# Three clears of the query banks instead of nine at the start of an attention kernel

## Chip, cores and metric

The kernel runs on one core of a Trainium2 chip. The metric is the device time of one execution in microseconds; the median of three executions of the kernel before is 211.36 us. Engines are named as in the profile: PE is TensorE's matmul side and PEld its weight loads, DVE is VectorE, ACT is ScalarE, POOL is GpSimd, SP issues DMAs.

## The reference

Two sequences of 1024 rows with 256 channels go through a star-shaped attention with 16 heads of 64. Each position looks at four keys: its two neighbours, itself, and one conditioning vector that is the same for the whole sequence.

```python
q  = (x @ WQ_w + WQ_b).reshape(Bx, Lx, nh, d)
k  = (x @ WK_w + WK_b).reshape(Bx, Lx, nh, d)
ak = (ax @ WK_w + WK_b).reshape(Bx, 1, nh, d)
av = (ax @ WV_w + WV_b).reshape(Bx, 1, nh, d)
pad_k   = jnp.pad(k, ((0, 0), (1, 1), (0, 0), (0, 0)))
k_shift = jnp.stack([pad_k[:, t:Lx + t] for t in range(3)], axis=3)
K = concat([ak, k_shift]);  V = concat([av, k_shift])
scores = einsum('blhd,blhjd->blhj', q, K) / sqrt(d)
alphas = softmax(scores)
att    = einsum('blhj,blhjd->blhd', alphas, V)
return x + att.reshape(Bx, Lx, nh * d) @ WO_w + WO_b
```

## The kernel before

The 2048 rows are cut into 16 tiles of 128 rows. Every engine has one instruction stream written out by hand, and semaphores alone set the order between the streams; nothing is scheduled by a program. A float32 product is made of three matmuls (`three`, lines 596 to 598) on a high and a low part of each operand: high by high, low by high, high by low. ACT makes the high parts, DVE or POOL the low ones.

The eight PSUM banks are named `bank` in the trace. Three of them (`q_ps`) take the queries, two the keys (`k_ps`), two the transposed attention rows and odd setup work (`at_ps`), one the output. A query bank is never started afresh by its matmuls. ACT writes the bias into it (`seed_q`, line 323), and every query matmul then adds to what is there. For this the banks have to be in the state that a matmul with `start=True` leaves, so PE's stream begins with clears: matmuls of zeros by zeros over the whole bank, taken round robin over the three banks. `zeros` is a part of `at_hi` that POOL fills first (line 245), which is why the trace names the clears `bank<-at_hi`.

```python
pe.wait_ge(s_zeros, 1)
for n in range(CLEARS):
    ins = pe.matmul(q_ps[n % NQ][:, :], zeros[:, 0:P], zeros, start=True, stop=True)
ins.then_inc(s_clear, 1)
key_first()
```

ACT waits for `s_clear` once, ahead of its first `seed_q`. After the clears PE's stream goes on as follows. `key_first` waits for the small constants (`s_col`) and for the first half of the key weights (`s_wk[0]`), and begins with `cond_columns(wk_raw, 0)`: eight full-precision matmuls with two columns each (line 652), shown as sixteen in the trace. It then waits for `s_wkhi`, the high part of the weights, which ACT makes (line 357) after the high part of the first inputs (line 354). Twelve matmuls of 512 columns follow (lines 611, 616, 621), and a second `cond_columns`. Behind `key_first` come the keys of tile 1, the queries of tile 0, and `make_a`, which folds the conditioning key into the query weights.

SP issues nearly all DMAs in one row. The weights and inputs are issued at the start. Then SP waits for the keys of tile 0 and of tile 1 (`s_ksb`), sends the row-shifted copies of the keys (lines 201 to 213), and only behind those the load of the output weights `wo` (line 219). From tile to tile the loop of PE takes a query, a key block, the transposes and the projection of different tiles in turn, so that the engines work on neighbouring tiles at the same time.

Of the kernel before, what the change touches and what calls it, by code (L numbers as in the profile page):

```python
# [12 lines left out]
def program(nc, x, xt, cols, wq, wqt, bq, wk, bk, wv, wo, bo, out):  # L13
# [9 lines left out]
    CENTRE = 1  # L23
    RING = 4
    HALF = 512
    CLEARS = 9
    SCALE = float(D) ** -0.5
    SA = B * H
    GROUP = 4
# [24 lines left out]
    with ExitStack() as ctx:  # L54
# [539 lines left out]
        def _(pe):  # L594
# [128 lines left out]
# [3 lines that stand above are left out]
# [72 lines left out]
```

## Time and profile before

| what | value |
|---|---|
| executions | 209.39, 211.36, 213.41 us; median 211.36 us |
| profiled execution, its own time | 213.19 us |
| its span, first to last instruction | 211.4 us |
| mean granted TensorE clock | 0.935 of full speed |
| PE busy | 192.2 us (91%) |

The span is what the rows below add up to; 1.8 us of the profiled execution lie around it. The granted clock is given as a share of 2.4 GHz, so 0.50 is 1.2 GHz. Times in rows are in us from the first instruction, durations named "mean" or "min/median/max" in ns.

### The profile page before, as it was taken

To read this page: it belongs to the slowest core of one execution; us is meant where nothing else is said; L and a number is where in the kernel's file an instruction comes from. 1 tells how busy PE (TensorE), PEld (TensorE's weight loads), DVE (VectorE), ACT (ScalarE), POOL (GpSimd) and SP (SyncE) were. 2 spreads that over 40 slices of the span, in tenths; PEclk is the share of its full clock that TensorE was granted. 3 is DMA by queue.
4 is the path that set the end of the run, shared out by engine and by line. 5 is a ranking of instruction groups with operands and counts; after the bars stand their busy time and mean duration, and the time that the engine had idled before them with its cause. 6 is when DMAs were issued, how large, how long until landed. Compare 5 with 4: busy or idle time off the path is not lost.

```text
span 211.4 us, 3567 instructions
## 1 busy us (share of the span) xinstructions
PE 192.2 (91%) x1156; PEld 173.2 (82%) x1156; DVE 166.0 (79%) x205; ACT 136.7 (65%) x423; POOL 144.7 (68%) x62
## 2 busy tenths in 40 slices
PE   7499959988999999999999999999999969777585
PEld 6488539887879999989898989899999969667474
DVE  0354666698915989999989899998989899999720
ACT  2536164283574959786868788695959596684830
POOL 1460184918646597999897979998797979995000
PEclk9769995875799999999999999999999999996999
DMA  6966699975054524670737072537435252000000
GB/s 213 385 200 191 191 247 266 260 181 157 3 157 142 145 78 126 199 203 26 222 103 222 5 225 59 169 89 233 131 95 172 56 150 74 25 5 21 25 25 28
DMA packets 15110, 29.09 MB, mean 138 GB/s; under 512 B 2706, under 2 KB 9363, under 8 KB 15092
## 3 DMA queue, kind: packets, MB, share of 16 engines
q1 hardware_dynamic: 14672, 28.59, 46.8%
q10 hardware_dynamic: 420, 0.28, 0.4%
q8 instruction: 9, 0.15, 0.3%
q14 instruction: 9, 0.07, 0.1%
HBM read 9.99 MB, written 2.10 MB: 57 GB/s over the span
## 4 chain that ended last, share of the span: by engine, by line
PE 63%; DVE 14%; DMA 10%; ACT 6%; SPq 3%; issue 3%; ACTq 0%; DVEq 0%
PE bank L596 17%; PE bank L598 16%; PE bank L597 16%; DVE bank L525 6%; PE bank L702 5%; DVE qk L482 4%; DMA keys<-keys 4%; DMA xt_raw<-in_xt 3%; DMA wo_raw<-in_wo 3%; PE bank L719 2%; ACT weighted L337 2%; DVE at_lo L488 2%; PE bank L685 2%; PE bank L742 1%; PE bank L611 1%
## 5 line engine op out<-in xcount | busy, mean ns | idle before, releaser
L284 POOL TENSOR_TENSOR weighted<-keys,alpha 128x2176 f32<-128x2176 f32 x15 | 59.5, 3968 | 7.0 <-DVE alpha L553 6.7
L337 ACT ACTIVATE weighted<-keys,alpha 128x64 f32<-128x64 f32 x226 | 58.8, 344 | 0.1
L482 DVE TENSOR_TENSOR qk<-bank,keys 128x1152 f32<-128x1152 f32 (+1 forms) x45 | 53.1, 1219 | 6.2 <-PE bank L598 4.5
L525 DVE TENSOR_REDUCE bank<-qk 128x48 f32<-128x3072 f32 x16 | 53.6, 3351 | 0.1
L291 POOL TENSOR_TENSOR weighted<-weighted 128x1024 f32<-128x1024 f32 x15 | 36.0, 2399 | 21.3 <-ACT weighted L337 21.1
L596 PE MATMUL bank<-wo_hi,at_hi 128*128 128x256 f32 x128 | 37.9, 296 | 8.6 <-ACT bank L443 8.6
L596 PE MATMUL bank<-wq_hi,xt_hi 128*128 128x384 f32 (+3 forms) x98 | 37.6, 384 | 0.6 <-ACT bank L323 0.5
L287 POOL TENSOR_TENSOR weighted<-weighted 128x1024 f32<-128x1024 f32 x15 | 36.8, 2451 | 1.2
L598 PE MATMUL bank<-wo_lo,at_hi 128*128 128x256 f32 x128 | 36.1, 282 | 0.0
L597 PE MATMUL bank<-wo_hi,at_lo 128*128 128x256 f32 x128 | 36.0, 282 | 0.0
L598 PE MATMUL bank<-wq_lo,xt_hi 128*128 128x384 f32 (+3 forms) x98 | 33.7, 344 | 0.0
L597 PE MATMUL bank<-wq_hi,xt_lo 128*128 128x384 f32 (+3 forms) x98 | 33.7, 344 | 0.0
L596 PEld LDWEIGHTS bank<-wo_hi,at_hi 128*128 128x128 f32 x128 | 24.3, 190 | 11.2 <-issue 10.8
L323 ACT ACTIVATE bank<-bias 128x384 f32<-128x384 f32 (+2 forms) x48 | 22.2, 463 | 13.5 <-DVE alpha L553 9.1
L597 PEld LDWEIGHTS bank<-wo_hi,at_lo 128*128 128x128 f32 x128 | 24.4, 191 | 0.4
L596 PE MATMUL bank<-wk_hi,xt_hi 128*128 128x512 f32 x60 | 24.5, 409 | 0.0
L598 PEld LDWEIGHTS bank<-wo_lo,at_hi 128*128 128x128 f32 x128 | 24.3, 190 | 0.0
L598 PE MATMUL bank<-wk_lo,xt_hi 128*128 128x512 f32 x60 | 24.1, 402 | 0.0
L488 DVE TENSOR_TENSOR at_lo<-bank,at_hi 128x512 fp32r<-128x512 f32 x32 | 21.8, 683 | 2.8 <-ACT at_hi L348 1.8
L597 PE MATMUL bank<-wk_hi,xt_lo 128*128 128x512 f32 x60 | 23.9, 398 | 0.0
L315 ACT ACTIVATE keys<-bank 128x512 f32<-128x512 f32 x32 | 18.8, 594 | 7.6 <-PE bank L598 4.3
L596 PEld LDWEIGHTS bank<-wq_hi,xt_hi 128*128 128x128 f32 x98 | 20.1, 205 | 3.0 <-ACT bank L323 1.7
(86 smaller groups left out, 283.9 us busy)
## 6 DMA issues: line engine op xcount, KB each, us to landing
keys<-keys SPq DMA_DIRECT2D x32, 448.0 KB, 4.4
x_raw<-in_x SPq DMA_DIRECT2D x4, 512.0 KB, 4.0
out<-y SPq DMA_DIRECT2D x16, 128.0 KB, 2.5
keys<-keys SPq DMA_DIRECT2D x32, 60.0 KB, 4.3
xt_raw<-in_xt SPq DMA_DIRECT2D x3, 512.0 KB, 7.9
keys<-in_wqt SPq DMA_DIRECT2D x1, 1028.0 KB, 10.6
weighted<-in_wk SPq DMA_DIRECT2D x2, 512.0 KB, 4.2
weighted<-in_wq SPq DMA_DIRECT2D x2, 512.0 KB, 6.7
```

What stands on the lines that cost most here:

```text
L284: pool.tensor_tensor(now.rearrange("p (h d) -> p h d", d=D), of.rearrange("p (h d) -> p h d", d=D), a, ALU.mult).then_inc(s_wm, 1)
L287: pool.tensor_tensor(weighted[:, t % 2, 0, :], weighted[:, t % 2, 0, :], weighted[:, t % 2, 1, :], ALU.add).then_inc(s_w01, 1)
L291: pool.tensor_tensor(weighted[:, t % 2, 0, :], weighted[:, t % 2, 0, :], weighted[:, t % 2, 2, :], ALU.add).then_inc(s_att, 1)
L315: act.activation(keys[:, j % RING, CENTRE, n * HALF:(n + 1) * HALF], k_ps[n][:, :], ACT.Copy).then_inc(s_ksb, 1)
L323: act.activation(q_ps[n][:, 0:c1 - c0], bias[:, c0:c1], ACT.Copy).then_inc(s_qbias, 1)
L337: ins = act.activation(weighted[:, t % 2, 2, c0:c0 + D], keys[:, t % RING, 2, c0:c0 + D], ACT.Copy, scale=alpha[:, t % 2, S0 + k:S0 + k + 1])
L482: dve.tensor_tensor(qk[:, :, c0:c1], q, keys[:, t % RING, :, c0:c1], ALU.mult).then_inc(s_qk, 1)
L488: dve.tensor_tensor(at_lo[:, t % 2, half, :], at_ps[n][:, :].rearrange("p (k t) -> p k t", t=P), at_hi[:, t % 2, half, :].bitcast(F32), AL ...
L525: dve.tensor_reduce(s[:, 1:, :], qk[:, :, :].rearrange("p s (h d) -> p s h d", d=D), AX_X, ALU.add).then_inc(s_score, 1)
L596: pe.matmul(out_ap, hi, w_hi, start=first, stop=False, skip_group_check=True)
L597: pe.matmul(out_ap, lo, w_hi, start=False, stop=False, skip_group_check=True)
L598: return pe.matmul(out_ap, hi, w_lo, start=False, stop=last, skip_group_check=True)
```

## The change

One constant: the loop of clears runs three times instead of nine, so each of the three query banks is cleared once instead of three times.

```diff
-    CLEARS = 9
+    CLEARS = 3
```

On PE this is one row at the head of the stream; the row above it is the jump into PE's part of the program, the rows below it are `cond_columns` and the first key matmuls.

```order
 L593 UNCONDITIONAL_BRANCH
-L725 MATMUL bank<-at_hi 128x512 x9
+L725 MATMUL bank<-at_hi 128x512 x3
 L652 MATMUL bank<-col,weighted 128x2 x8
 L611 MATMUL bank<-wk_hi,xt_hi 128x512 x2
```

Six matmuls are gone and nothing else moved: the streams of DVE, ACT, POOL and SP are the same in both kernels.

## Rows read from the trace of the kernel before

**Rows 1.** Chain of work that ended last, start: start us, us, what

```profile
1.17 6.58 DMA xt_raw<-in_xt
7.77 0.63 ACT xt_hi L354
8.40 0.95 ACT wk_hi L357
9.40 1.22 PE bank L611 x2
10.62 0.85 PE bank L616 x2
...
14.99 0.60 ACT keys L315
15.61 0.62 SPq L207
...
21.98 6.41 DMA wo_raw<-in_wo
```

**Rows 2.** PE in order of time: start, us, line [idle before <-releaser]

```profile
1.31 3.64 PE L725 MATMUL bank<-at_hi 128*128 128x512 f32 x9 [1.31 <-POOL at_hi L245]
4.79 1.84 PE L652 MATMUL bank<-col,weighted 128*128 128x2 f32 x16
9.40 1.22 PE L611 MATMUL bank<-wk_hi,xt_hi 128*128 128x512 f32 x2 [2.77 <-ACT wk_hi L357]
...
12.98 1.74 PE L621 MATMUL bank<-wk_lo,xt_hi 128*128 128x512 f32 x4
14.55 1.84 PE L652 MATMUL bank<-col,weighted 128*128 128x2 f32 x16
...
16.80 0.40 PE L598 MATMUL bank<-wk_lo,xt_hi 128*128 128x512 f32 x1
17.04 0.40 PE L596 MATMUL bank<-wk_hi,xt_hi 128*128 128x512 f32 x1
```

**Rows 3.** ACT in order of time: the first seed of a query bank

```profile
16.42 0.50 ACT L323 ACTIVATE bank<-bias 128x384 f32<-128x384 f32 x1
```

**Rows 4.** DMA issues: KB each, median us from issue to landing

```profile
weighted<-in_wk SPq DMA_DIRECT2D x2, 512.0 KB, 4.2
...
col<-in_cols ACTq DMA_DIRECT2D x1, 14.0 KB, 3.7
```

**Rows 5.** All engines in order of time: the issues of these two loads

```profile
0.73 0.40 ACTq L296 DMA_DIRECT2D col<-in_cols  x1
...
0.74 0.86 SPq L184 DMA_DIRECT2D weighted<-in_wk  x2
```

**Rows 6.** Lines 725 and 611 alone: duration ns min/median/max, first and last start

```profile
L725 PEld LDWEIGHTS bank<-at_hi x9: 187/334/338, 1.3 to 4.3; 128*128 128x128 f32 x9
L725 PE MATMUL bank<-at_hi x9: 390/632/796, 1.3 to 4.6; 128*128 128x512 f32 x9
...
L611 PE MATMUL bank<-wk_hi,xt_hi x4: 628/628/795, 9.4 to 11.7; 128*128 128x512 f32 x4
```

**Rows 7.** Stretches: length, PE busy (x), granted clock, DMA share, GB/s

```profile
6.00:8.00 2.00, 0.63 (x6) 0.89 0.98 372
8.00:10.00 2.00, 0.60 (x2) 0.50 1.00 405
...
12.00:14.00 2.00, 2.00 (x6) 0.50 0.83 266
14.00:16.00 2.00, 2.00 (x17) 0.90 0.00 0
16.00:18.00 2.00, 2.00 (x12) 1.00 0.31 76
...
52.00:54.00 2.00, 2.00 (x11) 0.50 0.00 0
...
68.00:70.00 2.00, 2.00 (x20) 1.00 0.00 0
```

**Rows 8.** Chain, two groups of eight float32 transposes of line 702

```profile
52.26 1.71 PE bank L702 x8
...
68.93 0.87 PE bank L702 x8
```

**Rows 9.** DVE in order of time: the low part of the key weights

```profile
9.66 2.35 DVE L461 TENSOR_TENSOR wk_lo<-weighted,wk_hi 128x1024 fp32r<-128x1024 f32 x2
```

## Prediction

> **What bounds the kernel now.** I read the chain of work that ended last from its start, because the change touches only the first microseconds. The reader should see that PE is not in it until 9.40 us [rows 1]. The chain begins with the load of the first inputs, which takes 6.58 us, goes on to ACT's high part of the inputs (7.77) and of the key weights (8.40), and reaches PE only with the first key matmul at 9.40. From there it runs through the key matmuls, ACT's copy of the keys, SP's row of DMA issues from 15.61 on and the load of the output weights at 21.98. The start of the kernel therefore hangs on a load, and the clears are no part of that.
>
> Next I read PE alone [rows 2]. The nine clears begin at 1.31, when POOL has filled the zeros, and take 3.64 us to 4.95. The sixteen small matmuls of the first `cond_columns` follow at 4.79 (ends are modelled, so the two overlap) and end at 6.63. Then PE is idle for 2.77 us, and the row names ACT's weights of line 357 as what ends it. So whatever the clears cost, there are 2.77 us of waiting behind them before anything on the chain begins.
>
> Last I read the granted clock, since matmuls of zeros also keep PE active. It is 1.00 when the stretch at 6 us begins, falls inside that stretch, while PE is idle after 6.63, and is 0.50 from 8 us until it rises inside the stretch from 14 us [rows 7]. The rows from before the first recorded change of the clock can't be read as full speed: the clears themselves take 632 ns in the median with weight loads of 334 ns, and the key matmuls of the same width, which lie at 0.50, take 628 ns. Only the last clears are short (390 ns, weight load 187) [rows 6]. So the array really starts at 1.2 GHz and goes up near the end of the clears.
>
> **The change, part by part.** It removes six matmuls of 512 columns. At 1.2 GHz such a matmul takes 0.85 / 2 = 0.43 us from one to the next (the key matmuls of line 616) [rows 1]; all nine at that pace would be 3.8 us against the 3.64 seen, so the pace fits the row. Three clears then end near 1.31 + 3 x 0.43 = 2.6 us instead of 4.95. PE's work falls by about 2.3 us. On the path this is worth nothing: the cover is the wait up to 9.40. If that cover were gone, the cut would be worth up to 2.3 us.
>
> What follows the clears hardly moves either. `cond_columns` needs the constants, issued at 0.73 with 3.7 us to landing, so at 4.4 [rows 4, 5], and the first half of the key weights, which is one of two loads with a median landing of 4.2 us. Its first weight load therefore can't come before about 4.4, and its first matmul was at 4.79. The gain in its start is 0 to 0.4 us, and PE waits longer afterwards. I take 0.
>
> The signal to ACT that the banks are clear comes 2.3 us earlier. ACT's first seed runs at 16.42 [rows 3], more than 11 us after the clears, in either kernel. This is 0, and no other engine waits for the clears.
>
> The one thing that can cost is the clock. With 1.3 us of clears instead of 3.64 the rise near 4.2 may not come, and then `cond_columns` runs at 1.2 GHz. No row shows it there, so I bound it from both sides. At the lower end its sixteen matmuls stay at 1.84 us, as at full clock [rows 2], and the end stays near 6.6. The nearest row above is the float32 transposes of line 702, eight of which take 1.71 us at a granted 0.50 and 0.87 at 1.00 [rows 7, 8], a factor of 1.97. With it `cond_columns` takes 1.84 x 1.97 = 3.6 us. From a start at 4.4 to 4.8 it ends at 8.0 to 8.4, still 1.0 us ahead of 9.40. The upper end, if each took as long as a 512-column matmul at the low clock, is 16 x 0.43 = 6.9 us, an end at 11.5 and a loss of 2.1 us. I take the middle case, since it is the same kind of float32 weight-bound matmul: cost 0.
>
> From 9.40 on, the clock is 0.50 in the kernel before as well [rows 7]. The nine clears raised it, and it was lost again before the first matmul on the chain. What PE does from 9.40 to the rise in the stretch from 14 us is the same in both kernels, so I expect the rise at the same place.
>
> The Trainium skill speaks against this change: in "TensorE: Matmul & The Clock Gate", Part 1, it says that the throttled state is the default and that activity releases the throttle. By that rule the clears are a warm-up, and a shorter one leaves the array slow. The trace agrees with the rule and shows where the effect ends: the raised clock serves `cond_columns`, which has slack, and is gone when the keys begin [rows 7]. By the rule alone, with keys that found the array warm, the sum would be that of the first rival below; by the rows it is zero.
>
> The sum against the profiled execution is 213.19 + 0 + 0 + 0 = 213.2 us, between the ends of -0.4 and +2.1. That execution lies 1.8 us above the median of the three runs, near the slowest of them, so I set the forecast to the median: **211.4 us**.
>
> **The rivals.** First, slower: the warm-up does reach the key matmuls in ordinary executions. The profiled one is a single sample, and the runs differ by 4 us from lowest to highest, so the clock may fall later in others, or the inputs may land earlier. The place is the twelve key matmuls from 9.40 to 14.5. At full clock they are spaced 17.04 - 16.80 = 0.24 us [rows 2] instead of 0.43, but the last two need the low part of the weights, which DVE ends at 12.01 [rows 9]. So they end at 12.6 at the earliest, against 14.47, and the loss is up to 1.9 us, which SP's row behind the keys passes on: 213.3 us. It decides from the point at which the clock in the kernel before is still 1.00 at 9.40. Against it: the trace has 0.50 from before 8 us on, over a microsecond earlier, and the median duration of line 611 is that of the low clock [rows 6, 7].
>
> Second, slower: the rise that came inside the stretch from 14 us comes some microseconds later, because PE was less active early. Then the second `cond_columns` (14.55, 1.84 us) doubles, and the keys of tile 1 are 1.8 us late. SP waits for them before it loads the output weights. That gives about 213.2 us. Against it: from 9.40 to 14.5 PE is busy without a gap in both kernels, and the clock had been at 0.50 before.
>
> Third, faster: the stretched `cond_columns` makes PE active until 8.4 instead of 6.6, the wait before the keys shrinks to 1 us, and the clock rises earlier than in the stretch from 14 us. With a rise near 11 us the last eight key matmuls save 8 x (0.43 - 0.24) = 1.5 us, for 209.9 us. Against it: the same small matmuls let the clock fall after 6.63 although it was up [rows 2, 7].
>
> Fourth, the change doesn't do what it says. Three clears over three banks leave each with one `start=True` matmul, the order shows no other difference, and I see no way for the time to depend on a second clear. It would be 211.4 us again.
>
> **How the numbers follow.** The forecast has a chance of 0.74, the first rival 0.10, the second 0.07, the third 0.07, and the fourth, which gives the same time as the forecast, 0.02. The runs of the kernel before spread from 209.4 to 213.4, and the median of a few runs of the changed kernel can fall anywhere in the inner part of that. The rivals lie at 209.9 and at 213.2 to 213.3, inside the same spread; with the upper bound of the unknown cost (2.1 us) on top of the median the high end would be 213.5. I take 209.0 to 213.7. About 2% is what a measurement of this kernel can tell from no change, that is below 207.1 or above 215.6. No single rival reaches either; only one of them together with an unlucky draw does. So faster 0.03, same 0.92, slower 0.05.
>
> **What would show it.** In the profile of the changed kernel line 725 should have three matmuls that end near 2.6 us. The first matmul of line 652 should start at 4.4 to 4.8, and the sixteen should take 1.8 to 3.7 us and end before 8.5. The idle time ahead of line 611 should be 1.0 us or more and still be ended by ACT's line 357. The first seed of ACT should stay near 16.4, the chain should begin with the load of the inputs, and the granted clock should be 0.50 at 9.40 and rise near 14 us. I am wrong if line 611 waits for PE's own earlier work, if its matmuls start later than ACT's weights allow, or if the clock rises at a clearly different place and SP's load of the output weights moves with it.

## The result and the profile after

The changed kernel took 215.05 us (median of 4 executions, 214.07 to 215.66), the kernel before beside it 211.91 us (4 executions, 209.39 to 213.41). The ratio is 1.017 [1.009, 1.025]: slower, and by less than a clear 2%. The forecast of 211.4 us and its range up to 213.7 both missed.

Four executions are few here. Over all runs of the study the kernel before was executed 181 times, between 208.5 and 217.2 us, with a median of 213.02; the changed kernel 32 times, with a median of 214.69. The difference is **+1.66 us [0.85, 2.22]**, that is 0.8%. The ratios given below count only executions within 1.5% of the fastest of their kernel (by those alone nine clears have a median of 212.2 us and three of 214.1, much the same difference), so medians of all executions, with 95% intervals of their difference to 213.02, stand beside them, and the text goes by these medians.

The 3.65 us between forecast and result therefore have, to rounding, three parts. The three executions that the forecast stood on were 1.66 us low (213.02 - 211.36). The change costs 1.66 us. The four executions of the changed kernel were 0.36 us high.

The profiled execution took 214.07 us with a span of 212.2. First PE in order of time (start, us, line, idle time before and what ended it), against [rows 2]:

```profile
1.31 1.65 PE L725 MATMUL bank<-at_hi 128*128 128x512 f32 x3 [1.31 <-POOL at_hi L245]
4.37 3.57 PE L652 MATMUL bank<-col,weighted 128*128 128x2 f32 x16 [1.41 <-DMA col<-in_cols]
9.84 1.22 PE L611 MATMUL bank<-wk_hi,xt_hi 128*128 128x512 f32 x2 [1.90 <-ACT wk_hi L357]
```

The small matmuls lost the raised clock (3.57 us against 1.84) and still end 1.90 us ahead of the first key matmul, which waits for ACT as before. The start of the chain of work that ended last, against [rows 1]:

```profile
1.17 7.02 DMA xt_raw<-in_xt
8.21 0.63 ACT xt_hi L354
...
21.87 3.74 DMA wo_raw<-in_wo
...
31.40 10.43 DMA keys<-keys
42.02 3.50 DVE qk L482 x3
45.54 3.37 DVE bank L525
```

The same stretch of the chain of the kernel before:

```profile
32.54 8.71 DMA keys<-keys
41.44 3.50 DVE qk L482 x3
44.96 3.37 DVE bank L525
```

The reader sees three things. The chain starts 0.44 us later, because this load took 7.02 us instead of 6.58; nothing of the change lies ahead of it. At the issue of the copy that tile 1 waits for (line 201, one row of keys) the changed kernel is nevertheless 1.14 us ahead, at 31.40 instead of 32.54. That copy then takes 10.43 us instead of 8.71, and so tile 1's products begin at 42.02 instead of 41.44, its reduce at 45.54 instead of 44.96. What is lost up to here is lost in this transfer. It lands behind two large loads that SP issued before it. DMA issues of the changed kernel from 26.5 to 32 us (KB, us from issue to landing):

```profile
weighted<-in_wv SPq DMA_DIRECT2D x1, 1024.0 KB, 12.3
x_raw<-in_x SPq DMA_DIRECT2D x1, 512.0 KB, 14.3
...
keys<-keys SPq DMA_DIRECT2D x1, 4.0 KB, 10.4
```

Kernel before, from 28.4 to 33 us:

```profile
weighted<-in_wv SPq DMA_DIRECT2D x1, 1024.0 KB, 10.0
x_raw<-in_x SPq DMA_DIRECT2D x1, 512.0 KB, 11.7
...
keys<-keys SPq DMA_DIRECT2D x1, 4.0 KB, 8.7
```

In all traces of the study the row lands 0.2 to 0.4 us behind the load of x. Later on the two kernels keep step. DVE's reduces of tiles 4 and 15, changed kernel:

```profile
81.70 3.35 DVE L525 TENSOR_REDUCE bank<-qk 128x48 f32<-128x3072 f32 x1
...
189.24 3.35 DVE L525 TENSOR_REDUCE bank<-qk 128x48 f32<-128x3072 f32 x1
```

Kernel before:

```profile
80.94 3.35 DVE L525 TENSOR_REDUCE bank<-qk 128x48 f32<-128x3072 f32 x1
...
188.49 3.35 DVE L525 TENSOR_REDUCE bank<-qk 128x48 f32<-128x3072 f32 x1
```

From tile 4 to tile 15 both take 107.5 us, and the difference stays at 0.75 us. Whatever decides between them has done so by 80 us.

What did move is in a line of the DMA view that the prediction did not use: the queue that carries instructions. Changed kernel, DMA view of the stretch from 34 to 38 us (queue: packets, MB, share of 16 engines):

```profile
DMA packets 686, 1.35 MB, mean 338 GB/s; under 512 B 41, under 2 KB 466, under 8 KB 685
q8 instruction: 1, 0.02, 1.7%
```

Kernel before, from 20 to 24 us:

```profile
DMA packets 562, 0.73 MB, mean 182 GB/s; under 512 B 110, under 2 KB 482, under 8 KB 561
q8 instruction: 1, 0.02, 1.5%
```

One packet of 16 KB starts at 21.96 us in the kernel before and at 35.13 us in the changed one. Only PE's stream differs between the kernels, so I take it for the next part of PE's program. The stretches around the two packets differ as well: length, PE busy (count), granted clock, DMA share, GB/s. Kernel before:

```profile
20.00:22.00 2.00, 2.00 (x14) 1.00 0.58 173
22.00:24.00 2.00, 2.00 (x10) 1.00 0.57 192
```

Changed kernel:

```profile
34.00:36.00 2.00, 2.00 (x13) 1.00 0.96 308
36.00:38.00 2.00, 1.55 (x7) 1.00 1.06 368
```

The early packet meets DMA engines that are little more than half busy, the late one full ones, while they carry the loads of the value weights and of x and the copies of the keys behind them.

### The profile page after: what moved, and what is told of

Same layout as the page of the kernel before. It is cut to its first block, busy times and chain, and to the rows that moved or that the text cites. A ratio compares the mean times of both kernels' runs of the same rounds, so it can differ in the third digit from the quotient of the medians.

```text
span 212.2 us, 3555 instructions
## 1 busy us (share of the span) xinstructions
PE 190.4 (90%) x1150; PEld 170.6 (80%) x1150; DVE 165.5 (78%) x205; ACT 136.5 (64%) x423; POOL 144.5 (68%) x62
## 4 chain that ended last, share of the span: by engine, by line
PE 65%; DVE 14%; DMA 10%; ACT 6%; issue 3%; SPq 1%; ACTq 0%; DVEq 0%
PE bank L596 17%; PE bank L598 17%; PE bank L597 17%; DVE bank L525 6%; PE bank L702 5%; DMA keys<-keys 5%; DVE qk L482 4%; DMA xt_raw<-in_xt 3%; PE bank L719 2%; ACT weighted L337 2%; DVE at_lo L488 2%; DMA wo_raw<-in_wo 2%; PE bank L685 2%; PE bank L742 1%; PE bank L611 1%
## 5 line engine op out<-in xcount | busy, mean ns | idle before, releaser
L596 PE MATMUL bank<-wq_hi,xt_hi 128*128 128x384 f32 (+3 forms) x98 | 36.6, 373 | 2.8 <-ACT bank L323 2.6
L597 PE MATMUL bank<-wq_hi,xt_lo 128*128 128x384 f32 (+3 forms) x98 | 32.6, 332 | 0.0
L598 PE MATMUL bank<-wq_lo,xt_hi 128*128 128x384 f32 (+3 forms) x98 | 32.5, 332 | 0.0
L596 PEld LDWEIGHTS bank<-wq_hi,xt_hi 128*128 128x128 f32 x98 | 19.1, 195 | 5.4 <-ACT bank L323 4.3
```

The costliest lines, as they stand in the source:

```text
L596: pe.matmul(out_ap, hi, w_hi, start=first, stop=False, skip_group_check=True)
L597: pe.matmul(out_ap, lo, w_hi, start=False, stop=False, skip_group_check=True)
L598: return pe.matmul(out_ap, hi, w_lo, start=False, stop=last, skip_group_check=True)
```

## The experiments

Three theories were tested. **Clock:** fewer clears warm PE less, and the keys or what follows run slower. **Position:** the clears matter only as instructions; with fewer of them PE's next instructions are fetched later, at a bad time. **Wait:** the late events make PE wait for the value weights near 39 us, and the clock falls at another place. A fourth possibility, that the first result was a draw, is weighed by the repeats.

The table collects what the texts below use: PE's matmuls as the profile counts them (each has a weight load, so two instructions), start of the instruction packet in us, start of tile 1's reduce in us, median of all executions of that kernel, and its difference to the nine clears. Where a kernel ran more than once, packet and reduce are those of each trace, in order.

| kernel | matmuls | packet | reduce, tile 1 | median us (n) | difference |
|---|---|---|---|---|---|
| nine clears | 1156 | 21.96, 21.40, 22.27 | 44.96, 44.11, 45.96 | 213.02 (181) | |
| three clears | 1150 | 35.13, 35.53, 34.67, 35.53 | 45.54, 46.50, 45.76, 46.96 | 214.69 (32) | +1.66 [0.85, 2.22] |
| three + 6 tiny | 1156 | 22.01, 21.25 | 44.99, 44.97 | 212.70 (24) | -0.33 [-0.77, 0.94] |
| nine, 3 blocks cut | 1150 | 27.83 | 45.81 | 215.18 (12) | +2.16 [1.08, 2.56] |
| three, two in full float32 | 1152 | 21.47 | 44.00 | 213.39 (12) | +0.37 [-0.86, 1.67] |
| six clears | 1153 | 21.62 | 46.25 | 213.25 (10) | +0.23 [-0.71, 1.44] |
| eighteen clears | 1165 | 19.63, 21.34 | 41.02, 43.00 | 211.39 (24) | -1.64 [-2.77, -0.79] |

### Both kernels again: `c9_again`, `c3_again`, `c9_third`, `c3_third`, `c3_fourth`

The two kernels unchanged.

> The kernel before, unchanged, with nine clears: a control for the scatter between executions and a second trace of the same kernel. Warm-up theory (the six clears change the granted clock in the first 60 us) and scatter theory (the 3 us between the two kernels are a draw from executions that differ by some microseconds whatever the clears do): both expect the same as before, 0.995 to 1.005. The trace tells them apart in another way: the warm-up theory needs the clock's first rises and falls at about the same moments as in the first trace (up near 4.2, down near 7.6, up near 14.4 us), the scatter theory lets them lie up to some microseconds apart.

> The changed kernel again, three clears. Warm-up theory: slower again by 1.0 to 2.5% (2 to 5 us), in every round. Scatter theory: 0.995 to 1.005, with executions on both sides of before.

> The kernel before once more, for another draw of the clock. In the two traces of nine clears the clock rose for good at 14.39 and 13.23 us after the first instruction, in the two of three clears at 15.37 and 14.77. First-rise theory (the clears shift, on the average, the moment at which the clock rises for the key matmuls, and the copies of the keys and all DMAs behind them follow): below 14.5 us again, and the reduce of tile 1 starts before 45.2 us (44.96 and 44.10 so far; 45.54 and 46.50 with three clears). Scatter theory: anywhere from 12.8 to 16.2, with no difference between the kernels. Time 0.995 to 1.005 of before.

> The changed kernel once more. First-rise theory: rise after 14.5 us, the keys of tile 0 copied after 15.8 us, SP waiting for the keys of tile 1 (its line 201 after 20.4 us), reduce of tile 1 after 45.2 us; 1.005 to 1.02 of before. Scatter theory: rise anywhere from 12.8 to 16.2, time 0.995 to 1.005.

> The changed kernel, on the same chip as the three kernels below. In three traces of three clears the DMA that fetches PE's next instructions (queue q8, 16 KB) came at 34.7 to 35.5 us, in all seven traces of kernels with six or more matmuls of zeros at 18 to 22.3 us. Position theory (what counts is where the end of a fetched block of PE's instructions falls in the program, six matmuls further on here): 34 to 36 us again, the wait before the transposes of line 668 under 1.3 us, no fall of the clock at 30 to 33 us, but one at 40 to 43 that lasts 13.7 us; 1.003 to 1.015 of before in the median of all executions. Activity theory (the six matmuls count by what they do to the clock before 10 us): the same time, but no reason for the fetch.

Nine clears gave 213.14 us (ratio to the kernel before 0.998 [0.989, 1.006]) and 212.79 (1.002 [0.997, 1.007]). Three clears gave 214.30 (1.014 [1.006, 1.023]), 213.23 (1.002 [0.997, 1.007]) and 214.81 (1.007 [1.003, 1.012]). The effect is there, but smaller than the first 3.1 us, and one of three repeats could not tell it from nothing. The clock rose at 13.2 to 15.6 us with nine clears and at 13.0 to 15.8 with three, which speaks against the clock theory for the warm-up as the cause. Nor is the clock lower on the whole: the mean granted clock is 0.954 over the 32 executions of three clears and 0.948 over the 177 of nine for which it is on record, and among those between 0.945 and 0.955 the medians are 215.1 and 212.1 us.

### More clears, and warm-up at other places: `c18`, `c18_again`, `c6`, `c3_late4`, `behind6`, `c18_split`

```diff
-    CLEARS = 9
+    CLEARS = 18          # c18, c18_again; 6 in c6
...
# c3_late4: three clears, and behind the first cond_columns(wk_raw, 0)
+   for _ in range(4):
+       pe.matmul(at_ps[1][:, :], zeros[:, 0:P], zeros, start=True, stop=True)
...
# behind6: this loop with CLEARS = 6, moved from the start to behind the first cond_columns(wk_raw, 0)
+   for n in range(CLEARS):
+       ins = pe.matmul(q_ps[n % NQ][:, :], zeros[:, 0:P], zeros, start=True, stop=True)
+   ins.then_inc(s_clear, 1)
...
# c18_split: eighteen, and between the halves of cond_columns(wv_raw, ...)
+   for _ in range(5):
+       pe.matmul(out_ps[:, :], zeros[:, 0:P], zeros, start=True, stop=True)
```

> Eighteen clears instead of nine: by the measured 0.43 us each at 1.2 GHz up to 4.2 us and 0.23 after, they end near 6.9 us, the first cond_columns near 8.7 us, still ahead of the first key matmul at 9.4. Warm-up theory: as fast as before or faster, up to 2 us (0.99 to 1.00), because the clock is kept up for longer ahead of the keys. Scatter theory: 0.995 to 1.005. If a clear cost its own time, it would be slower by 2 us.

> Eighteen clears again, the version with the lowest median so far (211.0 us against 212.9 of before and 214.7 of three). If this is no draw: 210.3 to 212.0 us, the keys of tile 0 copied before 14.5 us instead of 15.3 to 16.0. If it was one: 212.3 to 213.5 us.

> Six clears, which end near 3.9 us. If early clears matter by their amount, in between: 1.003 to 1.010 of before. If what matters is that nine clears bring the clock up at about 4 us in some executions, six do not reach that and are like three: 1.005 to 1.02. Scatter theory: 0.995 to 1.005.

> Three clears at the start and four further matmuls of zeros of the same width, into a bank that is not yet in use, behind the first cond_columns, where PE waits for ACT's weights (nearly from 7.9 to 9.8 us in the changed kernel). Warm-up theory: PE is active without a gap into the keys, so the clock rises 1 to 2 us earlier than near 15 us, and the time comes back to that of before or better (0.985 to 1.00 of before). Scatter theory: 0.995 to 1.005. If activity ahead of the keys does not matter but only the early clears do, as slow as three clears, 1.01 to 1.025.

> Six clears, all moved behind the first cond_columns, so that PE idles until about 4.4 us and then works without a gap into the key matmuls; no clear ahead of that. First-rise theory: what counts is PE's activity right ahead of the keys, so the clock rises at 11 to 14 us and the time is that of before or up to 1.5% better (0.985 to 1.00). If the early clears count: like three clears or worse, 1.01 to 1.03. If the six, at 0.43 us each, run into the keys (7.9 + 2.6 = 10.5 against 9.8), up to 0.7 us of the gain is lost.

> Eighteen clears, and five more matmuls of zeros of 512 columns between the two halves of the cond_columns of the value weights (line 749), into the output bank that is not yet in use. In every trace so far the clock fell a little after these thirty-two matmuls of two columns, at 40 to 46 us, and stayed at 0.50 for 3.4 to 13.7 us. If the small matmuls count as no work, the break keeps the clock up there: no fall before 50 us, the time from the reduce of tile 2 to that of tile 3 is 14.1 us instead of 15.9, and the median is 208 to 210 us, below the 211.0 of eighteen clears and the 212.9 of before. If not, 210.5 to 212.5.

Eighteen clears gave 211.01 us (ratio 1.000 [0.996, 1.005]) and 211.54 (0.984 [0.980, 0.989]); together they lie 1.64 us below nine clears. PE of `c18` in order of time:

```profile
1.31 6.53 PE L725 MATMUL bank<-at_hi 128*128 128x512 f32 x18 [1.31 <-POOL at_hi L245]
7.68 1.84 PE L652 MATMUL bank<-col,weighted 128*128 128x2 f32 x16
9.38 0.71 PE L611 MATMUL bank<-wk_hi,xt_hi 128*128 128x512 f32 x2
```

Here PE has no gap ahead of the keys, and the first two key matmuls take 0.71 us instead of 1.22. ACT's first copy of keys in `c18`:

```profile
12.38 1.09 ACT L315 ACTIVATE keys<-bank 128x512 f32<-128x512 f32 x2 [1.18 <-PE bank L621]
```

The same in the kernel before:

```profile
14.50 1.08 ACT L315 ACTIVATE keys<-bank 128x512 f32<-128x512 f32 x2 [3.25 <-PE bank L621]
```

The keys are there 2.12 us earlier (0.76 in the second trace, at 13.74, where the clock was back at 1.2 GHz from 11.38 to 14.80 us). This supports the clock theory upwards: a warm-up that reaches the keys is worth something. It is not shown alone, since eighteen clears also lengthen PE's program and no run padded nine to that length. Between nine and three the theory does not hold, because nine do not reach the keys (clock back at 1.2 GHz at 7.56 and 8.76 us, and not raised early in `c9_again`).

`c6` gave 213.25 us (ratio 1.014 [1.006, 1.021]), `behind6` 213.77 (1.006 [1.002, 1.010]; +0.75 us [0.08, 1.65]), `c3_late4` 211.71 (0.998 [0.991, 1.005]; -1.31 us [-1.89, 0.05]). The four matmuls of `c3_late4` lie in PE's wait ahead of the keys:

```profile
7.90 2.05 PE L610 MATMUL bank<-at_hi 128*128 128x512 f32 x4
```

All three have the packet at 21.1 to 21.6 us. By the ratio `c6` is a case against the position theory, with an early packet and as slow as three clears; by the medians it is as fast as nine. `behind6` was expected to be as fast as before or faster, and missed that. `c3_late4` has four matmuls more than three clears, and so an early packet as well as a warm-up: it can't tell clock from position, and its interval reaches zero. `c18_split` lengthened PE's work near 40 us by five matmuls to keep the clock up behind them; it gave 212.12 us (1.002 [0.996, 1.009]; -0.90 us [-2.44, 0.57]), no gain over `c18`, and its clock fell at 28.57 and 42.22 us all the same.

### Length of the program alone: `c3_pad6`, `c3_pad6b`, `c3_long2`, `c9_cond5`

Six matmuls of two columns put back the length of nine clears without their work; two of the three clears in full float32 put back work, and little length; the last cuts the length of nine clears to that of three behind them, by leaving out three of the eight matmuls of the first `cond_columns`, so that three column blocks of the conditioning key lack half of their sum.

```diff
# c3_pad6, c3_pad6b: three clears, and behind them
+   for _ in range(6):
+       pe.matmul(at_ps[1][:, 0:2], zeros[:, 0:P], zeros[:, 0:2], start=True, stop=True)
...
# c3_long2: three clears
+   z = zeros.bitcast(F32) if n < 2 else zeros
+   ins = pe.matmul(q_ps[n % NQ][:, :], z[:, 0:P], z, start=True, stop=True)
...
# c9_cond5: nine clears, in cond_columns
-   for k in range(EC):
+   for k in range(EC - 3 if w is wk_raw and c == 0 else EC):
```

> Three clears and six more matmuls of zeros with only two columns each, into a bank not yet in use: PE's program is as long as that of before, but PE does as little as with three clears. Position theory: the fetch comes near 21 us, the later picture of the clock is that of nine clears, and the time is that of before: 0.997 to 1.003 in the median of all executions. Activity theory: as slow as three clears, 1.003 to 1.015.

> Three clears and six tiny matmuls again. Position theory: fetch near 22 us, clock down at 30 to 33 us, 212.3 to 213.6 us. Activity theory: 213.8 to 215.5 us, and the first result (212.91) was a draw.

> Three clears of which two are done in full float32, which takes four times as long per column: PE is active for as long as with nine clears (2 x 1.7 + 0.43 = 3.8 us), in a program that is four matmuls shorter than that of before. Activity theory: as fast as before, 0.997 to 1.003, and in some executions the clock is up at 4 to 5 us. Position theory: if the fetch comes near 35 us, as slow as three clears, 1.003 to 1.015; if it comes near 21, as fast as before, and the run tells nothing between the two.

> All nine clears, but the first cond_columns does five of its eight matmuls, so three of eight column blocks of the conditioning key lack half of their sum; PE's program is thereby as long as with three clears (each of these float32 matmuls counts twice in the trace), and PE does almost all that it does before. Position theory: the fetch of PE's instructions comes at 34 to 36 us, and the time is that of three clears, 213.8 to 215.5 us in the median (1.004 to 1.012 of before). Activity theory: the time of before, 212.3 to 213.5 us, wherever the fetch falls.

`c3_pad6` gave 212.91 us (1.003 [0.998, 1.008]) and `c3_pad6b`, the same kernel, 212.69 (0.993 [0.989, 0.998]). Against three clears that is -1.99 us [-2.54, -0.53]. Its padding costs PE little and leaves the small matmuls at the low clock, as three clears do:

```profile
2.76 1.27 PE L728 MATMUL bank<-at_hi 128*128 128x2 f32 x6
4.31 3.57 PE L652 MATMUL bank<-col,weighted 128*128 128x2 f32 x16 [0.28 <-DMA col<-in_cols]
```

Its DMA view from 20 to 24 us has the packet:

```profile
q8 instruction: 1, 0.02, 1.5%
```

And the reduce of tile 1 starts where nine clears have it, against 46.96 in the run of three clears beside it:

```profile
44.99 3.36 DVE L525 TENSOR_REDUCE bank<-qk 128x48 f32<-128x3072 f32 x1
```

`c9_cond5` is the other corner: nine clears at full size, and a program as short as with three. It gave 215.18 us (1.008 [1.003, 1.013]), as slow as three clears:

```profile
1.31 4.21 PE L725 MATMUL bank<-at_hi 128*128 128x512 f32 x9 [1.31 <-POOL at_hi L245]
5.31 2.13 PE L652 MATMUL bank<-col,weighted 128*128 128x2 f32 x10
```

The position of the packet was expected at 34 to 36 us and was at 27.83, so that expectation missed in part. Its stretches:

```profile
26.00:28.00 2.00, 1.31 (x6) 1.00 0.59 168
28.00:30.00 2.00, 1.82 (x10) 1.00 1.03 270
```

The packet takes 0.93 us and lies across the edge of the full stretch. `c3_long2` gave 213.38 us (1.000 [0.995, 1.005]); with only two matmuls more than three clears the packet is back at 21.47 us. Its interval holds both 0 and +1.66, so its time decides nothing, but it shows that four instructions are enough to move the packet.

The four corners are: long program, nine clears 213.0; long program, three clears 212.7; short program, three clears 214.7; short program, nine clears 215.2. At equal length the work of the clears makes no difference that shows, at equal work the length of the program makes about 2 us.

### The wait for the value weights: `c3_fill_wv`, `c9_fill_y`, `c3_late_wo`

With three clears PE waits 1.49 us for the value weights at 39 us, and the granted clock then falls at 42.68 us; with nine clears it fell at 31.46 and again at 45.11. Three kernels filled one such wait, filled another, or made one longer.

```diff
# c3_fill_wv: three clears, ahead of pe.wait_ge(s_wv, 16)
# c9_fill_y:  nine clears, in make_a behind key(2, 0), ahead of pe.wait_ge(s_a, 1)
+   for _ in range(8):
+       pe.matmul(out_ps[:, :], zeros[:, 0:P], zeros, start=True, stop=True)
...
# c3_late_wo: three clears, on SP between the halves of wo
+   if n == 1:
+       for m in range(2):
+           sp.dma_start(spare[:, m, :], row(bq)[:, 0:64]).then_inc(s_spare, 16)
```

> Three clears, and eight matmuls of zeros of 512 columns (8 x 0.23 = 1.9 us at full clock) into the output bank not yet in use, just ahead of the wait for the value weights, where PE idles 1.1 to 2.7 us in the traces of three clears. The fetch stays late. If the loss comes from this wait, which lets the clock fall at 40 to 43 us for 13.7 to 17 us, the fall comes later or lasts less, and the median goes to 211.5 to 213.3 us. If the thirty-two small matmuls behind the wait bring the clock down anyway, 214 to 215.5 us.

> Nine clears, and eight matmuls of zeros of 512 columns (1.9 us) into the output bank not yet in use, behind the first half of the keys of tile 2, where PE waits 2.2 to 3.3 us for ACT in the traces of nine clears. The fetch stays near 22 us. Wait theory: the clock no longer falls at 30 to 33 us, PE comes to the value weights near 38 us and waits there, the clock falls at 40 to 43 us for 10 us or more, and the time is that of three clears: 213.8 to 215.5 us in the median. If the late fetch itself costs the time: as before, 212.3 to 213.6 us.

> Three clears, and SP issues two more DMAs of 256 bytes into a spare buffer between the two halves of the output weights, which by the measured 0.5 to 0.6 us for an issue puts off the second half and all behind it by about 1.1 us. The fetch stays late. Wait theory: PE waits 1.8 us or more near 28 us, the clock falls at 30 to 33 us, and the kernel gets faster by useless transfers: 212.3 to 213.6 us. If the late fetch itself costs the time: 214.2 to 216 us, the three clears plus up to 1.1 us.

`c3_fill_wv` gave 214.26 us (1.008 [1.004, 1.012]; +1.24 us [0.43, 2.09]). The wait is gone, and nothing is gained:

```profile
37.22 1.99 PE L748 MATMUL bank<-at_hi 128*128 128x512 f32 x8
39.44 4.01 PE L652 MATMUL bank<-col,weighted 128*128 128x2 f32 x32 [0.22 <-DMA weighted<-in_wv]
```

The clock fell at 42.73 us all the same. `c9_fill_y` filled the wait that precedes the fall near 31 us with nine clears. The fall there went away, and the one at 42 us appeared, much as with three clears:

```profile
30.00:32.00 2.00, 2.00 (x14) 1.00 1.06 244
...
42.00:44.00 2.00, 1.73 (x7) 0.63 0.99 208
```

Yet its packet is early (22.13 us) and its time 213.05 us (0.998 [0.994, 1.002]; +0.03 us [-0.54, 1.02]). `c3_late_wo` did the reverse: three clears, a PE wait of 3.78 us, and the early fall of the clock that nine clears have:

```profile
30.00:32.00 2.00, 1.22 (x5) 0.62 1.05 221
32.00:34.00 2.00, 2.00 (x7) 0.50 1.02 205
```

It gave 215.70 us (0.996 [0.989, 1.002] by the ratio; +2.67 us [0.88, 4.25] by all executions; the two disagree here, as for `c6` and for the first run of `c18`). Its packet came at 37.18 us. Its added issues alone were expected to cost up to 1.1 us, so this run decides little.

So the wait theory, which was mine for a time, does not carry the whole: with the clock pattern of three clears and an early packet the median is that of before. But the pattern has a price of its own. In the traces whose clock is low for 3.4 us from a fall between 39 and 48 us, the reduces of tiles 1 and 3 start 23.8 us apart; in those where it is low for 6.8 us or more, as in all four traces of three clears, 25.0 to 26.3 us apart. The reduce of tile 3 in `c9_again`, behind tile 1's at 44.11:

```profile
67.88 3.35 DVE L525 TENSOR_REDUCE bank<-qk 128x48 f32<-128x3072 f32 x1
```

The same in the changed kernel, behind 45.54:

```profile
71.77 3.35 DVE L525 TENSOR_REDUCE bank<-qk 128x48 f32<-128x3072 f32 x1
```

`c9_fill_y` paid this (25.4 us), and its reduce of tile 1 came at 43.88, earlier than in the three traces of nine clears. Two effects can have cancelled there.

### What is shown and what is not

Shown: the six removed matmuls cost time as instructions, not as work. In the traces of every kernel whose median lay more than 1 us above nine clears the instruction packet came at 27.8 us or later, in the others at 19.6 to 22.3. The line at 1 us was drawn afterwards: `behind6`, with an early packet, lies 0.75 us above nine clears, and its interval leaves out zero.

The traces split the loss in two. Tile 1's reduce starts at 46.2 us on average in the four traces of three clears and at 45.0 in the three of nine; single traces overlap, and `c6` has 46.25 with an early packet. From there to the reduce of tile 3 the averages are 25.6 and 24.5 us, which goes with the length of the clock's low stretch. The late packet could explain the first part directly, the second at most by way of the clock.

Argued only: that the packet itself does it. It lasts 0.93 to 1.43 us, with three clears in a stretch where the DMA engines are full, and what lands last there would then be late. The copy of line 201 took 10.4 to 11.8 us in the four traces of three clears, 7.9 to 8.7 in the three of nine and 8.25 and 8.61 with the padding; but `c6`, with an early packet, has 10.65. A rival is the order in the queues, which no run tested: in all seven traces with a packet at 27.8 us or later, a copy of tile 2 that SP issued behind this row landed ahead of it (41.39 and 41.83 us in the changed kernel), in two of the thirteen others it did. The Trainium skill, "Runtime: NRT & Kernel Launch", section "Instruction fetch mechanics", says that an engine's instructions are refilled in blocks of 16 KiB by a DMA queue of its sequencer, and that crossing a block's edge costs one bump of the DMA tail, "mostly hidden". The trace agrees on the block (nine packets, 0.15 MB in all). It disagrees on the cost, if the packet is the cause: by the page the change would cost about nothing, and the kernels whose packet falls among the copies are 1.2 to 2.7 us slower. The measurement decides.

Open: why four to twelve instructions move the packet by 6 to 14 us, when PE ran through far more than that in the time between; why it lies at 27.83 us in `c9_cond5` and near 35 us with three clears, at the same count; and why `c3_late_wo`'s times spread as they did. No run moved the packet without changing PE's program.

## Why the prediction was wrong

**What bounds the start** was right. The first key matmul still waits for ACT's weights of line 357, behind a load.

**The clears and their cover** were right. The three matmuls end at 2.96 us (2.6 was said) and the wait ahead of line 611 is 1.90 us (1.0 or more was said).

**The cost of the lost clock** was right in kind and size. The small matmuls start at 4.37 us, take 3.57 and end at 7.94; 3.6 us and an end at 8.0 to 8.4 had been worked out from the transposes [rows 8].

**Clock from 9.40 on.** The record of the changed kernel's clock begins with the rise at 15.37 us, against 14.39 before [rows 7], and reads 1.00 ahead of it; that the clock was 0.50 at 9.84 is read from the first two key matmuls, which take 1.22 us as before. Over repeats both kernels rise between 13.0 and 15.8 us, so "the same place" held.

**The sum failed: 213.19 + 0 + 0 + 0.** A term was missing. Everything was costed in the first 10 us, by work, waits and clock, and the fourth rival said "I see no way for the time to depend on a second clear". The way is the length of PE's program: with twelve instructions fewer the kernel is 1.66 us slower, with six tiny matmuls in their place it is as fast as before (212.70 against 213.02 us). The fetch of PE's next instructions moves with it, from 22 to 35 us. How the length becomes time stays open in part. The page of the kernel before lists the instruction queue with its nine packets, and the prediction did not ask where they fall.

**The base and the range failed too.** The sum came to 213.2 us and was then moved to the median of three executions, 211.4, when the profiled execution was close to the median of 181 (213.02). A median of three with 4 us between lowest and highest is a weak base, and the range inherited its place. On a base of 213.02 us the same sum would still have been 1.66 us low against 214.69.

**The rivals.** The first, a warm-up that reaches the keys, gives the right sign and almost the size (+1.9 us), but by coincidence: nine clears do not reach the keys. Eighteen did, in one of two traces up to their end. The second asked for a later rise, which does not show over the repeats. The third and fourth asked for no loss.

## What to carry to other kernels

An edit that removes instructions from an engine's idle time can still move a later instruction fetch of that engine, and here it cost time. Look for the instruction queue in the DMA view, note whether its packets fall where the DMA engines are full, and test with a few tiny instructions as padding before believing in a cause further away. Matmuls used as a warm-up did most here where they lasted until the first matmul on the path: eighteen clears, 211.4 us, beat both nine (213.0) and three (214.7).

## What the runs showed of the hardware

- The granted clock can fall from 2.4 to 1.2 GHz while PE is at work. In `c3_fill_wv` it fell at 42.73 us, during the 32 small matmuls of the value weights, with only 0.22 us of waiting ahead of them. In the traces of three clears it fell at 39.67 to 42.68 us; there PE had waited 1.49 to 2.67 us ahead of the same matmuls, and in `c3_fourth` the fall came in that wait. The stretch of the changed kernel in which it fell (0.67 is a mean of the two levels):

```profile
42.00:44.00 2.00, 0.82 (x8) 0.67 0.99 208
```

- The moments at which the clock rises and falls differ by up to 3 us between executions of one kernel (three clears: fall at 39.67 to 42.68), and the times spread by 8.7 us over 181 executions, far more than the effect in question.
- One 16 KB packet of instructions takes about 1.1 us, and its place went with the number of instructions ahead of it more than with how long they run: six tiny matmuls and six of 512 columns put it at the same 21 to 22 us. The number is not all, since `c9_cond5` and three clears have the same and 27.83 against 35 us.
- From 28 us until the row of line 201 lands the DMA engines are full in the kernel before as in the changed one (shares of 0.96 to 1.17 in stretches of 2 us), so tile 1's start hangs on what is queued there.
